# Destination rows of the second attention level: loaded by slot and spread by a scan, in place of gathers

## The diff under test

The first level multiplies each row that it stores by `head`, which is 1 at the head of a run and 0 at its other slots, so its table holds zero rows there. The second level no longer gathers destination rows: SyncE loads the 512 rows of the group as they lie in the table, TensorE transposes them as before, and a scan on VectorE (step `xs`) spreads the row of each head along its run; it takes the place of ScalarE's copy out of PSUM (`evD`). The scan needs a mask (`same_mask`, from `run_structure`), loaded for each group, and the row of the run that is open at the group's beginning; these 49 rows are gathered once at the start of the level and transposed. The subtraction `ahead` of the second level moves from VectorE to GpSimd, where the first level has it. The places of the second level are set anew; those of the first stay.

```diff
@@ run_structure
-    cols = [kept[n] for n in ("rate", "root", "head_root", "dst_rows", "put_rows")]
+    cols = [kept[n] for n in ("head", "rate", "root", "head_root", "dst_rows", "put_rows")]
...
+            sp.dma_start(s["same_mask"].rearrange("(g k) -> g k", g=NG), same[:, :]).then_inc(out, 16)
...
+            dve.tensor_copy(same[:, :], as_prv[:, :]).then_inc(mask_set, 1)
...
+            dve.tensor_copy(kept["carry_rows"][0:NG, :], head_row[:, 0:1]).then_inc(carry_set, 1)
@@ ATTEND_PLACES, second level
-    {"span": 7, "gs0": 12, "gs1": 32, "gs2": 62, "gs3": 65, "evS": 105, "gd0": 129, "turnS": 139, "gd1": 156,
-     "gd2": 163, "evD": 202, "x": 203, "gd3": 211, "qev": 215, "mask": 225, "lgev": 255, "turnD": 261, "q": 284,
...
+    {"span": 7, "gs0": 0, "gs1": 4, "gs2": 24, "gs3": 49, "mk": 56, "mask": 57, "dl": 58, "x": 91, "turnS": 203,
+     "evS": 218, "turnD": 247, "xs": 256, "q": 273, "k": 288, "qev": 290, "qk": 333, "lg": 343, "lgev": 361,
...
@@ attend, sync
+                elif k == place.get("dl"):
+                    sp.wait_ge(*turned[u].before(i))
+                    ph.stand(sp)
+                    sp.dma_start(flat(dst[u][:, :, :]), table_rows(s["table"][level], g)).then_inc(dst_in[u].sem, 16)
+                elif k == place.get("mk"):
+                    sp.wait_ge(*spread_ready[u].before(i))
+                    ph.stand(sp)
+                    sp.dma_start(same[u][:, :], over_partitions(s["same_mask"][bass.ds(g * GROUP, GROUP)])
+                                 ).then_inc(same_in[u].sem, 16)
@@ attend, gpsimd
+            if not first:
+                pl.indirect_dma_start(carry_rows[:, :], None, s["table"][level],
+                                      bass.IndirectOffsetOnAxis(ap=kept["carry_rows"][:, 0:1], axis=0)
+                                      ).then_inc(carry_in, 16)
...
-                elif k in dsts:
-                    t = dsts.index(k)
-                    pl.indirect_dma_start(
-                        dst[u][:, t, :], None, s["table"][level],
-                        bass.IndirectOffsetOnAxis(ap=dst_idx[:, ph.down(i, u), t:t + 1], axis=0)
-                    ).then_inc(dst_in[u].sem, 16)
...
-                elif k == place.get("diff"):
+                elif k == place["diff"]:
                     pl.wait_ge(*above_ready[u].at(i))
                     pl.tensor_tensor(ahead[u][:, :], logit[u][:, 0:GROUP], above[u][:, :], ALU.subtract
@@ attend, scalar
-                elif k == place["evD"]:
+                elif k == place.get("evD"):
                     act.wait_ge(*turned[u].at(i, 2))
                     act.activation(flat(dst_f[u][:, :, :]), flat(b[:, :, :]), ACT.Copy).then_inc(ends_ready[u].sem, 1)
...
-                    act.activation(flat(row[u][:, :, :]), flat(mixed[u][:, :, :]), ACT.Relu
-                                   ).then_inc(row_ready[u].sem, 1)
+                    ph.stand(act)
+                    for t in range(T):
+                        ins = act.activation(row[u][:, t, :], mixed[u][:, t, :], ACT.Relu,
+                                             scale=head[:, bass.ds(ph.down(i, u) * T + t, 1)])
+                    ins.then_inc(row_ready[u].sem, 1)
@@ attend, vector
+                if k == place.get("xs"):
+                    dve.wait_ge(*turned[u].at(i, 2))
+                    dve.wait_ge(*same_in[u].at(i))
+                    dve.wait_ge(*skip_mm[u].before(i))
+                    ph.stand(dve)
+                    dve.tensor_tensor_scan(out=flat(dst_f[u][:, :, :]), data0=same[u][:, :], data1=flat(b[:, :, :]),
+                                           initial=carry[:, bass.ds(ph.down(i, u), 1)], op0=ALU.mult, op1=ALU.add
+                                           ).then_inc(spread_ready[u].sem, 1)
...
-                    if not first:
-                        dve.wait_ge(*above_ready[u].at(i))
-                        dve.tensor_tensor(ahead[u][:, :], logit[u][:, 0:GROUP], above[u][:, :], ALU.subtract
-                                          ).then_inc(ahead_ready[u].sem, 1)
```

More of the change, by code:

```diff
@@ L404, in run_structure @@
     rate, root, head_root = (ph.sb(n, [NG, GROUP]) for n in ("rate", "root", "head_root"))
-    mask, far = ph.sb("mask", [NG, GROUP], BF16), ph.sb("far", [NG, GROUP], BF16)
+    mask, far, same = (ph.sb(n, [NG, GROUP], BF16) for n in ("mask", "far", "same"))
     slot, head_slot = ph.sb("slot", [NG, GROUP]), ph.sb("head_slot", [NG, GROUP])
@@ L408, in run_structure @@
     head_part, head_row, put_row = (ph.sb(n, [NG, GROUP]) for n in ("head_part", "head_row", "put_row"))
-    cols = [kept[n] for n in ("rate", "root", "head_root", "dst_rows", "put_rows")]
+    cols = [kept[n] for n in ("head", "rate", "root", "head_root", "dst_rows", "put_rows")]
     start_rows = ph.sb("start_rows", [N // 400, 400], I32)
-    bank = [ph.psum(f"bank{q}", [P, T, P]) for q in range(7)]
+    bank = [ph.psum(f"bank{q}", [P, T, P]) for q in range(8)]
     loaded, unit_set, zero_set = ph.sem("loaded"), ph.sem("unit_set"), ph.sem("zero_set")
@@ L416, in run_structure @@
     mask_set, cols_set = ph.sem("mask_set"), ph.sem("cols_set")
-    rows_set = ph.sem("rows_set")
+    rows_set, carry_set = ph.sem("rows_set"), ph.sem("carry_set")
     ids_in, start_set, start_out = ph.sem("ids_in"), ph.sem("start_set"), ph.sem("start_out")
@@ L430, in _ @@
                 sp.dma_start(kept[name][:, :, :], w[name]).then_inc(ids_in, 16)
-            sp.wait_ge(mask_set, 2)
+            sp.wait_ge(mask_set, 3)
             sp.dma_start(s["run_mask"], mask[:, :]).then_inc(out, 16)
             sp.dma_start(s["far_mask"].rearrange("(g k) -> g k", g=NG), far[:, :]).then_inc(out, 16)
+            sp.dma_start(s["same_mask"].rearrange("(g k) -> g k", g=NG), same[:, :]).then_inc(out, 16)
             sp.wait_ge(ids_in, 48)
-            sp.wait_ge(out, 32)
+            sp.wait_ge(out, 48)
         @block.gpsimd
@@ L450, in _ @@
             dve.memset(zero[:, :], 0.0).then_inc(zero_set, 1)
+            dve.memset(kept["carry_rows"][:, :], 0).then_inc(carry_set, 1)
             dve.memset(carried[:, :, :], 0.0).then_inc(zero_set, 1)
@@ L510, in _ @@
                                      in1=head_part[:, :], op0=ALU.mult, op1=ALU.add).then_inc(rows_set, 1)
-            for q in range(5):
+            dve.wait_ge(rows_set, 7)
+            dve.wait_ge(carry_set, 1)
+            dve.tensor_copy(kept["carry_rows"][0:NG, :], head_row[:, 0:1]).then_inc(carry_set, 1)
+            for q in range(6):
                 dve.wait_ge(turned, q + 1)
@@ L533, in _ @@
                       ).then_inc(carried_mm, 1)
-            for q, of in enumerate((rate, root, head_root, head_row, put_row)):
-                if q < 3:
-                    pe.wait_ge(chain, 11 + q)
+            for q, of in enumerate((head, rate, root, head_root, head_row, put_row)):
+                if q == 0:
+                    pe.wait_ge(edge, 3)
+                elif q < 4:
+                    pe.wait_ge(chain, 10 + q)
                 else:
@@ L996 @@
      "mean": 758, "mixed": 765, "st_row": 766},
-    {"span": 7, "gs0": 12, "gs1": 32, "gs2": 62, "gs3": 65, "evS": 105, "gd0": 129, "turnS": 139, "gd1": 156,
-     "gd2": 163, "evD": 202, "x": 203, "gd3": 211, "qev": 215, "mask": 225, "lgev": 255, "turnD": 261, "q": 284,
[L999 to L1002, removed]
+    {"span": 7, "gs0": 0, "gs1": 4, "gs2": 24, "gs3": 49, "mk": 56, "mask": 57, "dl": 58, "x": 91, "turnS": 203,
+     "evS": 218, "turnD": 247, "xs": 256, "q": 273, "k": 288, "qev": 290, "qk": 333, "lg": 343, "lgev": 361,
+     "v": 363, "skip": 376, "mx": 420, "diff": 423, "parts": 438, "pow": 439, "msg": 470, "tot": 492, "sum": 504,
+     "totT": 516, "inv": 524, "sumT": 533, "mean": 540, "mixed": 543, "x1T": 562, "stats": 565, "root": 574,
+     "x1ev": 580, "st_x1": 582, "scale": 600, "row": 605, "st_row": 619, "rowT": 622, "h_f": 633, "st_h": 640},
 )
@@ L1015, in attend @@
     minus_half = ph.sb("minus_half", [P, T])
-    src_idx, dst_idx = kept["src_ids" if first else "src_rows"], kept["dst_rows"]
+    src_idx = kept["src_ids" if first else "src_rows"]
+    head = flat(kept["head"][:, :, :])
     src, dst = ph.sbs("src", [P, T, D]), ph.sbs("dst", [P, T, D])
@@ L1030, in attend @@
     if not first:
+        same, carry_rows, carry = ph.sbs("same", [P, GROUP], BF16), ph.sb("carry_rows", [P, D]), ph.sb("carry", [P, P])
         x1_f, h_f = ph.sbs("x1_f", [P, T, P]), ph.sbs("h_f", [P, T, P])
@@ L1035, in attend @@
     src_in = ph.each("src_in", per=T, unit=16)
-    dst_in = ph.each("dst_normed", primed=True) if first else ph.each("dst_in", per=T, unit=16)
+    dst_in = ph.each("dst_normed", primed=True) if first else ph.each("dst_in", unit=16)
     mask_in, x_in = ph.each("mask_in", unit=16), ph.each("x_in", unit=16)
     turned = ph.each("turned", per=2, primed=True)
-    ends_ready = ph.each("ends_ready", per=2)
+    ends_ready = ph.each("ends_ready", per=2 if first else 1)
     qv_mm, kl_mm = ph.each("qv_mm", per=2), ph.each("kl_mm", per=2)
```

(27 more changed lines are left out.)

## The program it belongs to

```python
def _transformer_conv(x, src, dst, qw, qb, kw, kb, vw, vb, sw, sb):
    q = (x @ qw + qb).reshape(n, H, Dh)
    k = (x @ kw + kb).reshape(n, H, Dh)
    v = (x @ vw + vb).reshape(n, H, Dh)
    logits = jnp.einsum('ehd,ehd->eh', q[dst], k[src]) / jnp.sqrt(jnp.float32(Dh))
    m = jax.ops.segment_max(logits, dst, num_segments=n)
    e = jnp.exp(logits - m[dst])
    s = jax.ops.segment_sum(e, dst, num_segments=n)
    alpha = e / (s[dst] + 1e-16)
    out = jax.ops.segment_sum(v[src] * alpha[:, :, None], dst, num_segments=n)
    return out.reshape(n, H * Dh) + x @ sw + sb
...
h = jnp.maximum(_layernorm(x, axis=-1), 0.0)
h = _transformer_conv(h, src, dst, ...level 0...)
h = _transformer_conv(jax.nn.relu(h), src, dst, ...level 1...)
x = x + h
# then a SAGE layer, a GCN layer and a relational layer, each with its own norm and residual
```

## The kernel as it stood

| | |
|---|---|
| time, median of 3 runs | 4902.45 us (4901.0 to 4907.6) |
| profiled execution: time, span | 4913.4 us, 4911.6 us |
| granted TensorE clock, mean | 0.867 |
| busy over the span | TensorE 75%, VectorE 63%, ScalarE 47%, GpSimd 65% |

### Profiler output for the unedited kernel

The page is one execution under the profiler, slowest core; times in us unless marked ns, Lnnn a source line. Parts: engine busy times, 40 slices in busy tenths (PEclk is TensorE's granted clock), DMA queues, the critical chain, the costliest instruction groups (busy, mean ns, idle before and its releaser), DMA issues. The chain is left out here.

```text
span 4911.6 us, 70735 instructions
## 1 busy us (share of the span) xinstructions
PE 3699.6 (75%) x19256; PEld 2584.4 (53%) x19256; DVE 3111.9 (63%) x8199; ACT 2319.4 (47%) x5100; POOL 3211.2 (65%) x2961
## 2 busy tenths in 40 slices
PE   3999999999858876887859985654544555699897
PEld 2777777777735543554535553433333343455554
DVE  4888888888659975776733333434543333488887
ACT  2777787777647754555522222322222232222222
POOL 3777777777558866776744426646646666588787
PEclk9999999999979987988879996767776666799998
DMA  2666655455423333443446634534433332233333
GB/s 68 177 185 183 182 188 188 182 186 191 155 90 114 113 87 92 142 135 124 138 146 186 186 117 143 175 118 132 126 117 98 99 103 85 70 65 65 62 62 44
DMA packets 336588, 628.48 MB, mean 128 GB/s; under 512 B 76919, under 2 KB 128507, under 8 KB 336420
## 3 DMA queue, kind: packets, MB, share of 16 engines
q1 hardware_dynamic: 190148, 410.58, 25.6%
q0 software_dynamic: 103936, 139.12, 13.7%
q10 hardware_dynamic: 42336, 77.09, 4.2%
HBM read 282.67 MB, written 346.59 MB: 128 GB/s over the span
## 5 line engine op out<-in xcount | busy, mean ns | idle before, releaser
L1347 POOL DMA_INDIRECT sage_rows<-table,kept_src_rows x392 | 376.7, 961 | 358.0 <-PE sage_bank L333 136.0
L1347 POOL DMA_INDIRECT gcn_rows<-table,kept_src_rows x392 | 386.6, 986 | 215.4 <-issue 112.6
L696 PE MATMUL dense_bank<-dense_w_lr,dense_g_f 128*128 128x128 f32 (+1 forms) x3136 | 368.7, 276 | 8.4 <-ACT dense_g_f L767 6.7
L1989 POOL DMA_INDIRECT out_x<-relational_total,relational_add_row x196 | 316.9, 1617 | 85.2 <-issue 77.6
L696 PEld LDWEIGHTS dense_bank<-dense_w_lr,dense_g_f 128*128 128x128 f32 (+1 forms) x3136 | 359.9, 193 | 10.0 <-ACT dense_g_f L767 7.7
L316 ACT ACTIVATE dense_h<-dense_xr,dense_norm_shift,dense_norm_scale 128x128 f32<-128x128 f32 (+1 forms) x784 | 311.3, 482 | 1.1 <-DVE dense_norm_shift L293 1.1
L1807 POOL DMA_INDIRECT out_x<-gcn_out_row,kept_put_rows x196 | 200.9, 1025 | 157.5 <-DVE gcn_out_row L1892 100.7
L2083 DVE SCALAR_TENSOR_TENSOR relational_message<-relational_high,relational_coef,relational_message 128x128 f32<-128x128 f32 x784 | 269.7, 349 | 48.5 <-PE relational_high L2029 26.0
L1376 DVE TENSOR_TENSOR_SCAN sage_sums<-run_mask,sage_sums,sage_bank 128x512 f32<-128x512 f32 (+1 forms) x98 | 125.4, 1280 | 247.4 <-PE sage_bank L333 192.9
L1376 DVE TENSOR_TENSOR_SCAN gcn_sums<-run_mask,gcn_sums,gcn_bank 128x512 f32<-128x512 f32 (+1 forms) x98 | 125.4, 1279 | 240.0 <-remote 134.8
L893 POOL DMA_INDIRECT row_of_node<-kept_slot_rows,kept_put_rows x196 | 194.4, 992 | 107.0 <-DVE dense_rate_b L826 57.1
(11 more groups left out here) (282 smaller groups left out, 10635.1 us busy)
## 6 DMA issues: line engine op xcount, KB each, us to landing
table<-dense_h SPq DMA_DIRECT2D x144, 512.0 KB
table<-dense_tab SPq DMA_DIRECT2D x144, 512.0 KB
attend_x_row<-slots_x_rows SPq DMA_DIRECT2D x98, 256.0 KB
table<-attend_row SPq DMA_DIRECT2D x98, 256.0 KB
sage_x_f<-slots_x_f SPq DMA_DIRECT2D x98, 256.0 KB
table<-sage_row ACTq DMA_DIRECT2D x98, 256.0 KB
slots_x_f<-sage_next_x ACTq DMA_DIRECT2D x98, 256.0 KB
gcn_own<-table SPq DMA_DIRECT2D x98, 256.0 KB
```

What stands on the lines that cost most here:

```text
L696: ins = pe.matmul(bank[u][:wd, j, :], g[:, j, :wd], w_lr[:, c, side * D:(side + 1) * D], start=(c == 0), stop=(c == 1))
L1347: pl.indirect_dma_start(self.rows[u][:, t, :], None, self.table, bass.IndirectOffsetOnAxis(ap=self.idx[:, self.ph.down(i, u), t:t + 1], ax ...
L1989: pl.indirect_dma_start(out, bass.IndirectOffsetOnAxis(ap=add_row[u][:, t:t + 1], axis=0), total[u][:, t, :], None, compute_op=ALU.add).th ...
```

## Measured

The edit saved 2.4% of the run time.

| | before | after |
|---|---|---|
| time, median | 4908.59 us (10 runs, 4898.94 to 4929.23) | 4793.07 us (9 runs, 4772.57 to 4804.62) |
| ratio | 1 | 0.9758, 95% interval 0.9737 to 0.9779 |
| profiled execution: span | 4911.6 us | 4794.1 us |
| granted TensorE clock, mean | 0.867 | 0.885 |

What follows compares the result with a forecast made beforehand. The prediction took GpSimd to set the second level's pace, with VectorE the next limit and TensorE nearly as full. From 4902 us it took off 127 and added 10, giving 4785 us, range 4750 to 4830.

Steps and rivals of the forecast that it cites:

- GpSimd would need at most 8.9 us a group: Second level: without the destination gathers (5.25 us) and with the subtraction (1.36 us), GpSimd needs at most 8.9 us, from 12.8.
- VectorE would be the next limit at 9.6 us, with 10.2 us taken: Second level: VectorE's 9.03 us a group loses a 0.69 us subtraction, gains a 1.27 us scan; 10.2 taken for waits.
- 2.6 us in each of 49 groups, 127 us: Second level: each of 49 groups becomes 2.6 us shorter, 127 us in all.
- Filling and draining left as they are: Second level: the times to fill and drain were assumed unchanged.
- 10 us for the first level, the run structure and the carried rows: Outside the second level's steady groups: 10 us added for the first level, longer run structure and gather of carried rows.
- 1.02 us: First level: four activations instead of one cost ScalarE 1.02 us more a group, expected to hide in its 1.6 us wait.

## Looking back

### Why the prediction held, and where its terms were off

The prediction was 4785 us, the measured median 4793.07 us, against 4908.59 us before. The cause that it named is the one that the runs show: the second attention level went at the pace of GpSimd's own instructions, and the change takes the four destination gathers of each group, 5.25 us, out of that queue. In the kernel before, GpSimd's work and short pauses came to 12.0 of the 12.8 us that a group took. With those gathers issued again into a tile that nobody reads, the changed kernel took 4961.2 us; with four GpSimd subtractions in their place, which move nothing by DMA, it took 4929.2 us; the kernel before took 4908.6 us. Those subtractions also slowed VectorE, so that the second figure alone would not settle it. With the gathers replaced by one load in the kernel before, and nothing else changed (the rows not spread, so this much of the work was left out), it took 4759.6 us. So neither the new order of steps, nor the traffic, nor the wait for rows to land made the bulk of the difference.

Every gather shows as about 1 us of GpSimd and a pause of 0.3 us, while the load that replaces four of them appears on GpSimd not at all. The Trainium skill, page "DMA: Bandwidth & Descriptors", section "SWDGE vs HWDGE vs iDMA", says that for a DMA issued from GpSimd a GpSimd core computes the descriptors in software, while for a DMA issued from SyncE or ScalarE dedicated hardware makes them, without software. The trace agrees: the busy time of GpSimd in 100 us of the level fell from 79.67 to 64.69 although groups pass faster.

Step by step:

- GpSimd would need at most 8.9 us a group, and so fall behind the other engines: right. It was busy 6.5 us a group (64.69 of 100 us, at 10.03 us a group) with pauses of 1.0 us, and waited 85.4 us in 400 for VectorE. The 8.9 us was an upper bound, since it counted the whole 12.8 us a group as GpSimd's, of which 0.8 us was waiting for VectorE.
- VectorE would be the next limit at 9.6 us, with 10.2 us taken because the order was set for other waits: the size was right, 10.03 us, though no row stood behind the 0.6 us of allowance, so that its fit is in part luck. What sets the pace is VectorE together with TensorE. VectorE is busy 9.2 us (439.22 of 480 us) and waits 0.7 us a group for the transposes that its scan reads. With the subtraction, 0.73 us, put back on VectorE, a group took 11.20 us and the kernel 4851.6 us, so VectorE's time is on the path. The step missed that TensorE's stands on it as well: in that run the groups in which TensorE's clock fell took 12.3 us on average, the others 10.9.
- 2.6 us in each of 49 groups, 127 us: too much by 13. The 12.8 us a group came from a stretch in the middle of the level. Over all 48 intervals between `total` scans, of which VectorE does one a group, the old level averaged 12.41 us, since its first and last groups passed in 9 to 10 us; 595.8 less 481.5 us is 114.3 us.
- Filling and draining left as they are: wrong for the filling. The time from the level's first GpSimd instruction to its first `total` scan fell from 57.6 to 37.4 us, 20.2 us that the sum lacked. The gathers are behind it: the filling took 37.4 to 46.1 us in the four kernels without destination gathers, 37.6 where the kernel before had them replaced by one load, and 57.6 and 61.5 us in the two kernels with them, the second of which makes no use of their rows. By what path they lengthen it stays open. In the kernel before, the second group's first product waited 20.25 us (1.77 after), but for a late copy by ScalarE of rows that TensorE, by its record, had transposed some 20 us earlier, and not for the rows to arrive.
- 10 us for the first level, the run structure and the carried rows: more than the traces show. The four activations that make a stored row of the first level, in place of one, cost ScalarE 0.65 us more a group, not 1.02 us, and this hid in its wait for GpSimd's subtraction: 8.15 us a group instead of 8.14. The first level took 442.6 us after and 438.9 before, but 438.8 to 442.8 us in the three other kernels with the changed first level and 441.0 in one with the old first level, so that a cost of up to 4 us cannot be told from the spread. Nor does the longer run structure show: the first level began at 1388.8 to 1390.6 us in the four kernels that have it, and at 1387.8 and 1393.4 in the two that do not.

That the total came within 8 us of the forecast is partly luck. Two of the misses partly cancelled: 13 us too much for the steady groups, 20 us left out of the filling. The second level gained 134 us in the profiled executions, and the whole span only 117.5 us. Of the difference 10.2 us lie in SAGE, GCN and the relations, whose code is the same; that part measured 2387.8 to 2408.5 us in the six traces, so this is within the spread between executions and no sign of an effect of the change. It stood, by chance, where the forecast had its 10 us of allowance.

### To carry to other kernels

Where gathers are issued by an engine that also does arithmetic, count each gather as that engine's time, with the pause behind it (here 1.3 us for 128 rows), and compare the sum for a group with the group's period; when they match, as here (12.0 of 12.8 us), one plain load issued elsewhere can be worth more than a scan of 1.3 us on another engine costs. Take the period from the first to the last group and not from the middle, and look at the filling on its own, since the gathers lengthened it as well (57.6 against 37.4 us). A floor after such a change can be estimated before it is made, from the stretch where the old limiter has run out of work. Here that stretch gave 9.03 us a group; with the gathers replaced and all else as before a group took 9.42 us, so the waits between the remaining engines come on top.

### What the hardware showed that was not expected

In these runs the granted clock did not go with TensorE's busy share. With the destination gathers issued again for nothing, a group every 13.62 us, TensorE was busy 68.52 us of the 100 from 2150 and the clock stood at 1.00; with the subtraction on VectorE it was busy 339.85 of 400 us, and the clock was 0.95; with the added subtractions on GpSimd it was busy 405.30 of 500 us, and the clock was 0.88. With the subtraction on VectorE the lower clock in turn lengthened the loop that set the pace, so that a group took 1.17 us more for 0.73 us of added work. The full clock of the kernel after is thus not the cause of its gain, since with the gathers issued for nothing the clock was nearly full (0.95 over 500 us) and the gain was gone.
